# Graph network and expert layers: loading and counting in one stage, expert results scattered straight to the output

### Which function is being tuned?

```python
deg = segment_sum(ones, dst) + 1                      # counted at the start
x = x + gcn(layernorm(x))                             # three graph convolutions
x = x + ffn0(layernorm(x))                            # experts mixed by one routing
x = x + attend(layernorm(x))                          # graph attention
h = layernorm(x)                                      # last layer: top-1 of 8 experts
probs = softmax(h @ gate_w + gate_b); idx = argmax(probs); prb = max(probs)
pos = rank of the row among the rows of its expert;  kept = pos < C      # C = 977
buf[idx, pos] = h
hmid = relu(buf @ w1 + b1);  ybuf = hmid @ w2 + b2    # w1 256x1024, w2 1024x256 each
x = x + nan_to_num(ybuf[idx, pos] * prb * kept, 0, 1e4, -1e4)
```

### What does the change do?

`load_inputs` and `degrees` become one stage, `load_and_count`: the targets are loaded first on SyncE's queue, then `x`, then the sources, and the zero fill of the slot table moves to the end of the same queue. DVE scales the weights and goes straight on to counting. `attend` stores `x` to the output as its tiles are finished. A slot now carries the raw row and four numbers (probability, scale, minus mean times scale, node number); `dispatch` has a ring of 14 and reads its index from `m.to`. In `expert_slots` ScalarE norms the rows ahead of the transposes, GpSimd adds the raw row to the result and scatters the sum by the node number to the output, and rows lie in three sets of buffers in the memory of `x`. Loops over experts are written out. `results` and `collect` are gone.

```diff
-def load_inputs(nc, m, a, slots):
-def degrees(nc, m, root_row):
+def load_and_count(nc, m, a, slots, root_row):
 # vector
...
+            nc.vector.tensor_scalar(m.w2[:, k, :], m.w2[:, k, :], inverse[:, k:k + 1], None, ALU.mult)
+            dve.wait_ge(targets_landed, 32)
             nc.vector.tensor_scalar(hi_i[:], m.dst[:], 7, None, ALU.logical_shift_right).then_inc(ints_done, 1)
 # sync
+            sp.dma_start(m.dst[:, 0:m.full_chunks], a["dst_main"]).then_inc(targets_landed, 16)
...
+            sp.dma_start(m.x[:, 0:m.full_tiles, :], ...).then_inc(m.x_landed, 16)
...
+            sp.dma_start(m.src[:, 0:m.full_chunks], a["src_main"]).then_inc(sources_landed, 16)
...
+                sp.dma_start(slots[lo * P:hi * P, :]..., m.zero[:]...).then_inc(m.slots_zeroed, 16)
             sp.wait_ge(root_kept, 1)
 # attend, sync
+            for t in range(0, m.full_tiles, 4):
+                sp.wait_ge(used, t + 4)
+                sp.dma_start(out[t * P:(t + 4) * P, :]..., m.x[:, t:t + 4, :]).then_inc(rows_stored, 16)
...
+            sp.wait_ge(rows_stored, 16 * (m.full_tiles // 4 + 1))
 # dispatch
-    R = TILE_RING
+    R = DISPATCH_RING
-                nc.vector.tensor_scalar(ring[:, j, 0:D], tile_of(m.x, t), m.mean[:, ds(t, 1)], m.scale[:, ds(t, 1)],
-                                        ALU.subtract, ALU.mult).then_inc(rows_ready, 1)
+                nc.vector.tensor_copy(ring[:, t % R, 0:D], m.x[:, t, :]).then_inc(rows_ready, 1)
-                nc.scalar.copy(ring[:, j, D:D + 1], m.prob[:, ds(t, 1)]).then_inc(prob_ready, 1)
-                nc.scalar.copy(index[:, j:j + 1], m.to[:, ds(t, 1)]).then_inc(index_ready, 1)
+                nc.scalar.copy(ring[:, t % R, D:SLOT_WIDTH], m.extra[:, t, :]).then_inc(extra_ready, 1)
 # expert_slots, scalar
+            def norm_rows(e, i):
+                b = e % ROW_BUFFERS
+                act.wait_ge(rows_landed[b][i], (e // ROW_BUFFERS + 1) * 16)
+                if e:
+                    act.wait_ge(turned, (e - 1) * TE + i + 1)
+                nc.scalar.activation(normed[:, i, :], rows[:, b, i, 0:D], ACT.Identity, bias=rows[:, b, i, D + 2:D + 3],
+                                     scale=rows[:, b, i, D + 1:D + 2]).then_inc(rows_normed, 1)
+                        if h == 0 and not last:
+                            norm_rows(e + 1, f)
 # expert_slots, gpsimd
-                    pool.dma_start(results[ds(e * C + fresh[tile], P - skip), :], res[skip:P, i, :])\
-                        .then_inc(stored[i], 16)
+                    nc.gpsimd.tensor_tensor(res[:, i, :], res[:, i, :], rows[:, e % ROW_BUFFERS, tile, 0:D],
+                                            ALU.add).then_inc(home_added, 1)
+                    pool.wait_ge(home_added, n + 1)
+                    nc.gpsimd.indirect_dma_start(
+                        out=out[:, :], out_offset=bass.IndirectOffsetOnAxis(ap=home[:, e % 2, tile:tile + 1], axis=0),
+                        in_=res[:, i, :], in_offset=None, bounds_check=m.nodes - 1,
+                        oob_is_err=False).then_inc(stored[i], 16)
-def collect(nc, m, results, out):
```

More of the change, by code:

```diff
@@ L43 @@
 TURN_LAG = 2
+SLOT_WIDTH = 260
+NO_NODE = 8192
+DISPATCH_RING = 14
+ROW_BUFFERS = 3
 def ceil_div(a, b):
@@ L70, in __exit__ @@
             self.nc.all_engine_barrier(sem_only=True)
-def load_inputs(nc, m, a, slots):
+def load_and_count(nc, m, a, slots, root_row):
+    GROUP = 2 * CHUNK_RING
+    groups = m.chunks // GROUP
+    Q, T, B = BLOCK_TILES, max(m.tiles, BLOCK_TILES * GROUP_TILES), BLOCK_TILES * GROUP_TILES
+    assert B == m.tiles - min(GATHERED)
     n_main = m.full_tiles * P
@@ L109, in _ @@
[L109 to L175, removed]
@@ L214, in degrees @@
-def degrees(nc, m, root_row):
-    GROUP = 2 * CHUNK_RING
-    groups = m.chunks // GROUP
-    Q, T, B = BLOCK_TILES, max(m.tiles, BLOCK_TILES * GROUP_TILES), BLOCK_TILES * GROUP_TILES
-    assert B == m.tiles - min(GATHERED)
-    with Stage(nc) as ctx:
         buf = lambda name, shape, dt=F32: ctx.enter_context(nc.sbuf_tensor(name, shape, dt))
@@ new lines, in _ @@
+            dve.wait_ge(m.w_landed, 16 * 6)
+            nc.vector.tensor_tensor(square[:], m.w1[:], m.w1[:], ALU.mult).then_inc(w_squared, 1)
+            link(nc.vector.tensor_tensor(b_square[:], m.b1[:], m.b1[:], ALU.mult))
+            dve.wait_ge(w_summed, 1)
+            link(nc.vector.scalar_tensor_tensor(bound[:], m.ps[:, 0, 0:D], float(D), b_square[:], ALU.mult, ALU.max))
+            link(nc.vector.tensor_scalar(bound[:], bound[:], 4.0, 1e-30, ALU.mult, ALU.max))
+            link(nc.vector.tensor_scalar(power_i[:], bound[:].bitcast(I32), 23, None, ALU.logical_shift_right))
@@ new lines, in _ @@
+            link(nc.vector.tensor_scalar(power_i[:], power_i[:], 1.0, None, ALU.add))
+            link(nc.vector.tensor_scalar(power_i[:], power_i[:], 1, None, ALU.logical_shift_right))
+            link(nc.vector.tensor_scalar(power_i[:], power_i[:], -1.0, 205.0, ALU.mult, ALU.add))
+            nc.vector.tensor_scalar(power[:].bitcast(I32), power_i[:], 23, None,
+                                    ALU.logical_shift_left).then_inc(w_squared, 1)
+            dve.wait_ge(w_squared, 2)
+            nc.vector.tensor_tensor(m.b1[:], m.b1[:], power[:], ALU.mult)
@@ new lines, in _ @@
+            for k in range(DK):
+                nc.vector.scalar_tensor_tensor(m.w1[:, k, :], m.w1[:, k, :], 1.0 / ROW_SCALE, power[:],
+                                               ALU.mult, ALU.mult)
+            dve.wait_ge(w_spread, 1)
+            link(nc.vector.tensor_scalar(inverse[:].bitcast(I32), m.ps[:, 1:1 + DK, 0:1].rearrange("p k o -> p (k o)")
+                                         .bitcast(I32), -1.0, float(254 << 23), ALU.mult, ALU.add))
+            for k in range(DK):
+                link(nc.vector.tensor_scalar(m.w2[:, k, :], m.w2[:, k, :], inverse[:, k:k + 1], None, ALU.mult))
@@ L319, in _ @@
         def _(sp):
+            sp.wait_ge(pads_zero, 1)
+            sp.dma_start(m.dst[:, 0:m.full_chunks], a["dst_main"]).then_inc(targets_landed, 16)
+            sp.dma_start(m.dst[0:m.tail_edges, m.full_chunks:m.full_chunks + 1], a["dst_tail"])\
+                .then_inc(targets_landed, 16)
+            sp.wait_ge(pads_zero, 3)
+            sp.dma_start(m.x[:, 0:m.full_tiles, :],
+                         a["x"][0:n_main, :].rearrange("(t p) d -> p t d", p=P)).then_inc(m.x_landed, 16)
+            sp.dma_start(m.x[0:m.tail_nodes, m.full_tiles, :], a["x"][n_main:m.nodes, :]).then_inc(m.x_landed, 16)
+            sp.dma_start(m.src[:, 0:m.full_chunks], a["src_main"]).then_inc(sources_landed, 16)
+            sp.dma_start(m.src[0:m.tail_edges, m.full_chunks:m.full_chunks + 1], a["src_tail"])\
+                .then_inc(sources_landed, 16)
+            sp.wait_ge(m.zero_made, 1)
+            full = slots.shape[0] // P
+            half = full // 2
+            for lo, hi in ((0, half), (half, full)):
+                sp.dma_start(slots[lo * P:hi * P, :].rearrange("(t p) w -> p t w", p=P),
+                              m.zero[:].unsqueeze(1).to_broadcast([P, hi - lo, SLOT_WIDTH])).then_inc(m.slots_zeroed, 16)
+            sp.dma_start(slots[full * P:, :], m.zero[0:slots.shape[0] - full * P, :]).then_inc(m.slots_zeroed, 16)
             sp.wait_ge(root_kept, 1)
@@ new lines, in _ @@
+            nc.gpsimd.tensor_copy(m.iota_h[:], iota_wide_i[:])
+            nc.gpsimd.tensor_copy(m.part[:], m.part_i[:])
+            pool.wait_ge(zeroed, 4)
+            nc.gpsimd.affine_select(out=m.ident[:], in_=m.ident[:], compare_op=ALU.not_equal, fill=1.0, base=0,
+                                    pattern=[[-1, P]], channel_multiplier=1).then_inc(ident_made, 1)
+            pool.wait_ge(ident_made, 1)
+            nc.gpsimd.tensor_copy(m.ident_h[:], m.ident[:])
+            nc.gpsimd.affine_select(out=m.before[:], in_=m.before[:], compare_op=ALU.is_gt, fill=0.0, base=0,
+                                    pattern=[[1, P]], channel_multiplier=-1).then_inc(matrices_made, 1)
@@ new lines, in _ @@
+            for q in range(BLOCK_TILES):
+                nc.gpsimd.affine_select(out=m.pick_first[:, q, :], in_=m.pick_first[:, q, :], compare_op=ALU.not_equal,
+                                        fill=1.0, base=q * P, pattern=[[-GROUP_NODES, P]], channel_multiplier=1)\
+                    .then_inc(matrices_made, 1)
+                nc.gpsimd.affine_select(out=m.pick_all[:, q, :], in_=m.pick_all[:, q, :], compare_op=ALU.is_ge,
+                                        fill=0.0, base=q * P, pattern=[[-GROUP_NODES, P]],
+                                        channel_multiplier=1).then_inc(picked, 1)
@@ L326, in _ @@
+            pool.wait_ge(picked, BLOCK_TILES)
+            for q in range(BLOCK_TILES):
+                nc.gpsimd.affine_select(out=m.pick_all[:, q, :], in_=m.pick_all[:, q, :], compare_op=ALU.is_ge,
+                                        fill=0.0, base=GROUP_NODES - 1 - q * P, pattern=[[GROUP_NODES, P]],
```

(219 more changed lines are left out.)

147 lines of the change are left out of this document (74 added, 73 removed).

### What does the profiler show before the change?

How to read it: one execution, slowest core, us unless ns; L and a number is a source line. 1 busy time by engine, 2 the same in 40 slices (tenths; PEclk the granted TensorE clock), 3 DMA queues, 4 the chain that set the end, 5 groups by cost and what they waited for, 6 DMA issues and landing times. The chain is left out here.

```text
span 2915.7 us, 43448 instructions
## 1 busy us (share of the span) xinstructions
PE 2346.3 (80%) x14233; PEld 1649.0 (57%) x14233; DVE 1566.4 (54%) x3005; ACT 1019.7 (35%) x2492; POOL 1368.3 (47%) x1583
## 2 busy tenths in 40 slices
PE   3926999999869999999699985999683507999940
PEld 3814666667645555544355532999653406999940
DVE  4887999999771111102211064555587844667742
ACT  3334555555520000001100013545384514555520
POOL 0056777777417777750376640000237562344444
PEclk9997999999989999999899987999895557999975
DMA  6046888888646767640599931000031112323228
GB/s 223 0 125 216 302 302 318 311 310 297 216 136 218 227 222 225 224 155 0 181 300 301 296 101 37 0 0 0 8 91 51 41 51 69 112 80 96 66 58 139
DMA packets 243375, 445.14 MB, mean 153 GB/s; under 512 B 39732, under 2 KB 201667, under 8 KB 238104
## 3 DMA queue, kind: packets, MB, share of 16 engines
q1 hardware_dynamic: 172250, 231.51, 24.4%
q0 software_dynamic: 56112, 138.46, 16.1%
q10 hardware_dynamic: 14864, 73.25, 6.7%
HBM read 332.19 MB, written 115.82 MB: 154 GB/s over the span
## 5 line engine op out<-in xcount | busy, mean ns | idle before, releaser
L873 POOL DMA_INDIRECT e_row_ring<-table,row_source x960 | 915.5, 954 | 558.1 <-issue 509.4
L977 PE MATMUL ps<-e_counts,x 128*128 128x512 f16 (+1 forms) x3920 | 1032.8, 378 | 45.6 <-DMA e_counts<-counts 43.4
L977 PEld LDWEIGHTS ps<-e_counts,x 128*128 128x128 f16 x3920 | 371.7, 98 | 243.9 <-DMA e_counts<-counts 44.3
L898 DVE TENSOR_TENSOR e_row_hot<-row_place,ps 128x1280 f16<-128x1280 f16 x96 | 142.3, 1485 | 574.9 <-PE ps L1012 574.7
L817 ACT CAST e_staging<-ps 128x392 f16<-128x392 f32 x640 | 307.8, 487 | 246.8 <-PE ps L968 224.8
L1012 PE MATMUL ps<-e_row_ring,e_row_hot 128*128 128x256 f16 (+1 forms) x1920 | 339.6, 265 | 7.5 <-DMA e_row_ring<-table,row_source 7.5
L911 DVE TENSOR_TENSOR e_hot_hi<-digits,ps 128x1568 f16<-128x1568 f16 x160 | 284.9, 1780 | 0.0
L1012 PEld LDWEIGHTS ps<-e_row_ring,e_row_hot 128*128 128x128 f16 x1920 | 185.6, 99 | 151.3 <-DMA e_row_ring<-table,row_source 10.0
L968 PEld LDWEIGHTS ps<-e_hot_hi,e_hot_lo 128*128 128x128 f16 x1280 | 178.3, 146 | 140.6 <-ACT e_staging L817 27.8
L968 PE MATMUL ps<-e_hot_hi,e_hot_lo 128*128 128x196 f16 x1280 | 218.5, 257 | 21.7 <-DVE e_hot_hi L911 15.8
L908 DVE TENSOR_TENSOR e_hot_lo<-digits,ps 128x1024 f16<-128x1024 f16 x160 | 194.8, 1218 | 50.0 <-PE ps L968 48.9
(11 more groups left out here) (406 smaller groups left out, 4504.6 us busy)
## 6 DMA issues: line engine op xcount, KB each, us to landing
e_counts<-counts SPq DMA_DIRECT2D x168, 896.0 KB
counts<-e_staging ACTq DMA_DIRECT2D x40, 1568.0 KB
exp_w<-in_ffn_w SPq DMA_DIRECT2D x16, 1024.0 KB
e_row_ring<-table,row_source POOLq DMA_INDIRECT x960
table<-x SPq DMA_DIRECT2D x98, 128.0 KB, 2.0
exp_rows<-slots SPq DMA_DIRECT2D x64, 128.5 KB, 2.3
heads_table<-proj_out SPq DMA_DIRECT2D x49, 130.0 KB, 2.5
x<-in_x SPq DMA_DIRECT2D x1, 6144.0 KB
```

Of the source, the lines that this page charges most:

```text
L873: nc.gpsimd.indirect_dma_start(out=row_ring[:, x % (row_groups * G), :], out_offset=None, in_=table[:, :], in_offset=bass.IndirectOffsetOn ...
L898: nc.vector.tensor_tensor(row_hot[:, n % 2, :, :], m.row_place[:, listed(n // 2), first:first + half_tile].unsqueeze(2) .to_broadcast([P, ...
L977: mm = nc.tensor.matmul(block_ps(b, k), own[:, h, half_of(k, half)], ring[:, n % S, 0:tiles_of(b), h % L, :], start=(h == 0 and half == 0) ...
```

### How long did it take before?

| What | Value |
|---|---|
| median of three runs | 2921.13 us (2920.4 to 2923.77) |
| the profiled execution, its time | 2917.39 us |
| the profiled execution, its span | 2915.7 us |
| PE busy | 2346.3 us, 80% |
| DVE busy | 1566.4 us, 54% |
| GpSimd busy | 1368.3 us, 47% |
| ScalarE busy | 1019.7 us, 35% |
| mean granted TensorE clock | 0.908 of full speed |

### What was expected?

Bounds: transfers at the opening, TensorE in the expert stage, then the gather of results and output stores. 2921 - 25 (opening) - 94 (end) - 3 (dispatch) + 4 (norming) = 2803 us, range 2788 to 2820.

### Did it help?

Run time went down by 4.0%.

| What | Before | After |
|---|---|---|
| median | 2921.36 us (2920.4 to 2923.77, 4 runs) | 2804.05 us (2801.15 to 2805.99, 4 runs) |
| ratio to before | | 0.9596, 95% interval 0.9582 to 0.9611 |
| the profiled execution: time, span | 2917.39, 2915.7 us | 2801.15, 2799.4 us |
| PE, DVE busy | 2346.3, 1566.4 us | 2339.0, 1560.4 us |
| ScalarE, GpSimd busy | 1019.7, 1368.3 us | 1035.4, 1416.4 us |

A forecast was written before the change was run, and what follows sets the result against it.

The forecast's parts named there:

- The opening: Loading and counting merged: counting can begin when the weights are scaled, at 18.3 instead of 43.45 us, saving 25 us.
- The end: After the expert stage: collecting goes, GpSimd adds and scatters at about 2.3 us a tile, ending near 2822 us, saving 94.
- Dispatch: Dispatch stage: paced by GpSimd's issues, keeps its length but for some 3 us saved by longer ring and no index copies.
- Norming: Start of the expert stage: norming on ScalarE delays the first expert by about 4 us, later runs under TensorE.
- The store of x: Attention stage: the early store of x has idle transfer engines and should cost nothing.
- The expert stage: Later experts: ScalarE's norming and the added GpSimd work should run under TensorE, with no term in the sum.
- The rival: Expert stage: GpSimd's add and scatter hold TensorE's next half through shared buffers, 138 us on top, 2941 us; slower: chance 0.02.

### Why the prediction came out right, with terms that cancelled

The forecast was 2803 us; the changed kernel took 2804.05, ratio 0.9596 (0.9582 to 0.9611). The main cause of the saving is the collecting stage that is gone: with that stage alone left out of the kernel before, and x stored early, 2922.37 us became 2828.84. The second cause is the wait of the counting at the barrier behind the loading: with the two opening stages put back, the changed kernel took 2828.15 us, 22.2 more than a variant with one stage on the same chip. That variant has the zero fill issued early, as the kernel before has it.

**The opening, forecast -25 us, measured -23.4.** The step was that counting begins as soon as the weights are scaled. It does: DVE takes up the targets at 19.85 us, right behind the weights. The term was 1.6 us too large, because it kept the old 18.3 us for the weights, and they were ready 1.6 us later. That the slot fill stands last on its queue was a reason without weight in the merged stage: with the zero fill issued as early as before, the statistics started 15 us later and the stage ended no later (130.65 against 131.11 us). The prediction named the fill's end at 42.6 us and the barrier, but not that the one held the other: before the change ScalarE was busy issuing the fill until 42.57 us, and DVE went on at 43.45. Whether the barrier with the fill moved behind it would have given most of the saving stays open.

**The end, forecast -94 us, measured -88.3.** The prediction ended the kernel at 2822 us, 18 behind the bias of the last half (2803.88 us in the kernel before); it took 23.5 (2775.90 to 2799.4). This term was mis-sized in two places. It gave the scatters 2.3 us a tile, and their issues start 2.66 us apart on average (2782.88, 2785.64, 2788.30, 2790.85 us), since a wait of 0.80 us lies between an add and the scatter that reads it; with this the last issue ended some 1.3 us later behind the bias than forecast. And it let the kernel close 3.5 us after the last issue, where 7.5 us passed: the transfer landed 2.1 us after issue, and the closing waits came on top. That is the other 4 us. The row to size it by stood in the trace of before: there, too, 6.1 us lay between the end of the last store's issue (2909.64) and the end of the span.

**Dispatch, forecast -3, measured -2.3 for slot assignment and dispatch together.** Issues came every 1.29 us instead of every 1.33, which is 1.7 of it. The pause ahead of an issue was 0.30 us in both kernels; it is the issues that got shorter, most of them 0.98 us after the change and up to 1.11 before it, the first aside. Whether the ring or the missing copies of the index did that was not separated.

**Norming, forecast +4, measured +0.8 for the whole stretch from the last scatter to the first product.** The step failed in its reasoning. TensorE's transposes of eight tiles, at a granted clock of 0.50, and the splitting that they wait for set the pace: the starts of the first and the last pair of tiles lie 5.05 us apart in both kernels, and ScalarE norms one tile while TensorE turns another. The 4 us had no row behind them. What remains is that the first transpose starts 0.7 us later.

**The store of x, forecast 0, measured +0.6 us** for the attention stage; in the kernel without the collecting stage it was +1.5. Neither is clear of the spread between executions. The transfer engines were idle enough (their share rose from 0.19 to 0.33).

**The expert stage, forecast 0, measured -2.7 us.** An expert takes 46.23 us instead of 46.55. Rolling TensorE's loop up again left it at 46.25, and shrinking the add left it at 46.24, so neither explains it. The records show TensorE itself busy for less time, 274.5 us in six experts instead of 277.4, at full clock in both. Not tried were the loops of the other engines and the rows' new place; this stays open.

**The rival, 2941 us: GpSimd's new work holds TensorE.** It did not happen. TensorE is 99% busy after as before, and with the add cut from 256 columns to one the kernel took 2806.73 us, ratio 0.9598, against 0.9596, with the same rhythm of the experts. GpSimd is some 64% busy there, and the buffers are needed only once a half, so its work has room. One limit of this: most slots are empty with these inputs. The 64 scatters moved 1.54 MB in all, where the stores that they replace moved 8.01 MB and the gather 6.43, and the last four moved nothing that the profile shows, so how a fuller table fares, above all at the end, no run shows.

The mechanism held at both ends, but that the sum came out within about 1 us was luck. In the spans, 118 us were forecast and 116.3 measured. The end gave 5.7 us less than thought, the opening 1.6, dispatch 0.7, and the attention took 0.6 more. Against this stood the norming, 3.2 us cheaper, the experts, 2.7, and 1.0 between the opening and the attention, a stretch that varies by 7 us from one execution to the next.

### What carries over to other kernels?

Count a stage at the end by what stands alone in it: here a gather and a store of everything ran while the matrix engine had nothing to do, and per-tile work moved to an engine with room (GpSimd, from 40% to 64% busy) under a stage in which TensorE is 99% busy cost only its last four tiles. Look for a barrier behind which the first engine needs only an early, small part of what the stage before it loads, and see which engine reaches the barrier last and with what: here it was ScalarE, issuing a fill that the next stage did not need. When a tail is sized, take the time from the last issue to the end of the span from the old trace, and count the wait between an engine's result and the transfer that reads it.

### What did the runs show of the hardware that was not expected?

A GpSimd add of two buffers in SBUF slows DVE's own work on SBUF. The group by tile has, for the instruction that clamps a tile (engine, operation, count: duration ns min/median/max), first before the change, then after it, then with the add cut to one column:

```profile
L2429 DVE TENSOR_SCALAR exp_clamp<-exp_y x60: 278/286/490, 2459.4 to 2795.9; 128x256 f32<-128x256 f32 x60
```

```profile
L2422 DVE TENSOR_SCALAR exp_clamp<-exp_y x62: 284/825/846, 2434.1 to 2779.6; 128x256 f32<-128x256 f32 x62
```

```profile
L2422 DVE TENSOR_SCALAR exp_clamp<-exp_y x60: 279/288/514, 2440.6 to 2774.7; 128x256 f32<-128x256 f32 x60
```

The median goes from 286 to 825 ns and back to 288. How large it comes out depends on how the two engines fall together: in the three other variants that keep the full add it is 736, 738 and 488 ns, with means of 571 to 597 ns wherever the add is full, and of 313 to 338 where it is absent or narrow. In the tail of the changed kernel the predicated copy, some 0.45 us by itself, took 1.33 and 1.28 us where an add ran beside it:

```profile
2782.00 0.45 DVE L2442 COPY_PREDICATED exp_res<-exp_good,exp_clamp 128x256 f32<-128x256 int32 x1 [0.50 <-DVE exp_clamp L2434]
...
2783.83 1.33 DVE L2442 COPY_PREDICATED exp_res<-exp_good,exp_clamp 128x256 f32<-128x256 int32 x1
...
2786.54 1.28 DVE L2442 COPY_PREDICATED exp_res<-exp_good,exp_clamp 128x256 f32<-128x256 int32 x1
```

The second of these ends at 2785.16, 0.31 us after the add that began at 2784.11 and ran to 2784.85. The Trainium skill, page "SBUF — State Buffer", section "SBUF: two separate sides", says that the port pair which the two engines share is an exclusive lock: whichever instruction starts first has the pair to its end, and the other engine waits. The clamps agree with that rule: 825 ns is the 286 of the clamp and 539 ns of waiting, less than the 740 of an add. The two copies fit it less well: by the records each began 0.2 to 0.3 us ahead of the add and still lost 0.83 to 0.88 us, more than the whole add. It cost nothing under TensorE and is part of the longer tail, which is 21.3 us instead of 23.5 with the narrow add.

At the end an indirect scatter landed 2.1 us (median) after its issue, as direct stores of a tile did before the change (2.0 and 2.1). But these four scatters carried next to nothing: their slots are empty, and the queue moved 0.00 MB.

```profile
q0 software_dynamic: 192, 0.00, 0.6%
...
out<-exp_res,exp_home POOLq DMA_INDIRECT x4, 2.1
```

So the 2.1 us are what a scatter takes that moves no rows. The Trainium skill, page "DMA: Bandwidth & Descriptors", section "Anatomy of one DMA — SWDGE (gpsimd) path", gives about 2.0 us of fixed cost for one transfer, and this trace agrees. From 2503 to 2526 us, where the same queue moved 0.61 MB, the median of the four scatters issued was 2.8 us.
